# Rounding the feed-forward weights to −1, 0, +1: one chunk after another, or W1 and W2 side by side

## The chip, the cores and the metric

The kernel runs on the 8 cores of one Trainium2 chip. Each core takes one of the eight sequences of the batch and holds all weights in its own memory; the cores exchange nothing. The metric is the device time of the slowest core in microseconds (us).

The engines that appear below are PE (matrix multiplication), DVE and ACT (elementwise work), POOL and SP (here only issuers of DMAs). DMAs that POOL issues are the software_dynamic queue of the profile, those of SP the hardware_dynamic one. PE writes its results to PSUM; everything else lies in SBUF.

## The reference

One transformer layer over x of shape 8 x 4096 x 1024, with a layer norm before and after each half:

```python
def _quantize(W):
    gamma = jnp.mean(jnp.abs(W))
    return jnp.clip(jnp.round(W / (gamma + EPS)), -1.0, 1.0)

x = x + _layernorm(attention(_layernorm(x)))        # 16 heads of 64, causal
h = relu(_layernorm(x) @ _quantize(W1).T + b1)       # W1: 4096 x 1024
x = x + _layernorm(h @ _quantize(W2).T + b2)         # W2: 1024 x 4096
```

The two feed-forward matrices are rounded to −1, 0 or +1 after a division by the mean of their absolute values. An element becomes +1 where its scaled value exceeds 0.5, −1 where it is below −0.5, and 0 between.

## The kernel before

The program has three stages, with a barrier between one and the next at which every engine waits for the last work of all others.

1. **Attention.** It runs over two halves of the heads and eight groups of 512 rows. Beside it, W1 and W2 are read once in pieces of 128 x 1024 (list `gamma_chunks`, lines 323 to 352) to sum their absolute values. At the end two scale factors lie in `s_gs`: column 0 for W1, column 1 for W2.
2. **Rounding** (lines 637 to 696). W1 and W2, 16 MB of float32 each, are read again, rounded, and left in SBUF as bfloat16 in `s_w1qT` and `s_w2qT`. The projection `woT` is read here too, in one DMA by POOL that converts from float32 to bfloat16 on the way (the array holds 4 MB, 2 MB arrive).
3. **Projection and feed-forward**, over 32 tiles of 128 rows. PE works almost throughout.

Class `Sched` (lines 24 to 62) sets the order. The program is one list of operations; each engine runs its own in the order of that list. An operation waits for whatever last wrote what it reads, and for the readers and the writer of what it overwrites. It also follows, with a wait, an earlier operation of its own engine in such a case (PE alone is excepted). A DMA carries a key, and a DMA with the same key waits until the previous one with it has landed (lines 47 to 50).

In the rounding stage `quant_chunk` (lines 658 to 684) handles one chunk of 128 x 2048 floats, 1 MB. There are 32: 16 of W1, then 16 of W2. Even chunks are fetched by POOL into buffer 0, odd chunks by SP into buffer 1. On a chunk work, in this order: ACT `s_abs` = |w · scale| (L671) and `s_sg` = sign of w (L675), both from the staged chunk; DVE `s_msk` = `s_abs` > 0.5 (L678) and the product of `s_msk` and `s_sg` into the result (L681). All four kinds of buffers exist twice, one for even and one for odd chunks. The next DMA into a buffer waits until ACT has done `s_sg` of the chunk that lies in it.

Of the kernel before, what the change touches and what calls it, by code (L numbers as in the profile page):

```python
# [6 lines left out]
F32 = mybir.dt.float32  # L7
BF16 = mybir.dt.bfloat16
AF = mybir.ActivationFunctionType
ALU = mybir.AluOpType  # L10
AX = mybir.AxisListType

D = 1024
NH = 16
DH = 64
FF = 4096
# [118 lines left out]
def build_program(T=4096, debug=False):  # L135
    NT = T // 128
    NG = T // 512
    nc = bass.Bass("TRN2", target_bir_lowering=False)
    S = Sched()
# [3 lines left out]
    d_wkT = nc.dram_tensor("wkT", [D, D], F32, kind="ExternalInput").ap()  # L143
    d_wvT = nc.dram_tensor("wvT", [D, D], F32, kind="ExternalInput").ap()
    d_woT = nc.dram_tensor("woT", [D, D], F32, kind="ExternalInput").ap()
    d_w1T = nc.dram_tensor("w1T", [D, FF], F32, kind="ExternalInput").ap()
    d_w2T = nc.dram_tensor("w2T", [FF, D], F32, kind="ExternalInput").ap()
    d_bqT = nc.dram_tensor("bqT", [128, 8], F32, kind="ExternalInput").ap()
    d_bkT = nc.dram_tensor("bkT", [128, 8], F32, kind="ExternalInput").ap()
# [18 lines left out]
    with st:  # L168
# [23 lines left out]
        s_gs = st.enter_context(nc.sbuf_tensor("s_gs", [128, 2], F32))  # L192
# [58 lines left out]
        for nm, sb, pp, ppk in (("wq", s_wqT, pBA, "pBA"),  # L251
                                ("wk", s_wkT, pBB, "pBB")):
            for c in range(DC):
                S.add("ac", lambda e, c=c, sb=sb: e.activation(
                    s_sq[:], sb[:, c * D:(c + 1) * D], AF.Square),
                    reads=[(nm,)], writes=[("sq",)])
                for half in range(2):
# [4 lines left out]
                        reads=[("sq",), ("ones1",)], writes=[(ppk,)])  # L262
# [6 lines left out]
        with nc.sbuf_tensor("s_brow", [1, D], F32) as s_brow:  # L269
            for bi, dr in enumerate((d_bqr, d_bkr)):  # L270
                S.add("gp", lambda e, dr=dr: e.dma_start(s_brow[:], dr),
                      writes=[("brow",)], dma="brq")
                S.add("ac", lambda e: e.activation(
                    s_brow[:], s_brow[:], AF.Square),
                    reads=[("brow",)], writes=[("brow",)])
# [3 lines left out]
                    reads=[("brow",)], writes=[("nb",), ("brow",)])  # L279
        S.add("ac", lambda e: e.activation(  # L280
            s_nb[0:1, 0:64], s_nb[0:1, 0:64], AF.Ln),
            reads=[("nb",)], writes=[("nb",)])
        S.add("ac", lambda e: e.activation(
            s_nb[0:1, 0:64], s_nb[0:1, 0:64], AF.Exp, scale=0.5),
            reads=[("nb",)], writes=[("nb",)])
        S.add("dv", lambda e: e.tensor_scalar(
            s_nb[0:1, 0:32], s_nb[0:1, 0:32], 32.2, None, ALU.mult),
            reads=[("nb",)], writes=[("nb",)])
        S.add("dv", lambda e: e.tensor_add(
            s_nb[0:1, 0:32], s_nb[0:1, 0:32], s_nb[0:1, 32:64]),  # L290
            reads=[("nb",)], writes=[("nb",)])
        S.add("dv", lambda e: e.tensor_mul(
            s_nb[0:1, 0:16], s_nb[0:1, 0:16], s_nb[0:1, 16:32]),
            reads=[("nb",)], writes=[("nb",)])
# [5 lines left out]
            reads=[("nb",)], writes=[("nb",)])  # L300
        S.add("dv", lambda e: e.tensor_scalar(
            s_nb[0:1, 32:48], s_nb[0:1, 0:16], -1.0, None, ALU.mult),
            reads=[("nb",)], writes=[("nb",)])
# [3 lines left out]
            reads=[("nb",)], writes=[("nb",)])  # L307
        S.add("ac", lambda e: e.activation(
            s_nb[0:1, 56:64], s_nb[0:1, 48:56], AF.Exp, scale=-1.0),
            reads=[("nb",)], writes=[("nb",)])  # L310
        S.add("dv", lambda e: e.tensor_scalar(
            s_nb[0:1, 64:72], s_nb[0:1, 48:56], -1.0, None, ALU.mult),
            reads=[("nb",)], writes=[("nb",)])
        S.add("te", lambda e: e.matmul(
            pSC[:, 0:72], s_ones_rf[:], s_nb[0:1, 0:72], start=True, stop=True),
            reads=[("nb",), ("ones2",)], writes=[("pSC",)])
        S.add("dv", lambda e: e.tensor_copy(s_cneg[:, 0:72], pSC[:, 0:72]),
              reads=[("pSC",)], writes=[("cneg",)])
# [4 lines left out]
        gamma_chunks = []  # L323
        for half in range(2 * D // 128 // 2):
            pass
        for rc in range(8):
            for hh in range(4):
                gamma_chunks.append((d_w1T, rc, hh, 0))
        for rc in range(32):
            gamma_chunks.append((d_w2T, rc, None, 1))  # L330
        gamma_i = [0]
# [253 lines left out]
        for si, (p, g) in enumerate(seq):  # L585
# [27 lines left out]
            if p == 0 and g == NG - 1:  # L613
# [3 lines left out]
                    writes=[("pSC",)])  # L617
# [5 lines left out]
                    reads=[("gs",)], writes=[("gs",)])  # L623
# [3 lines left out]
                    writes=[("pSD",)])  # L627
                S.add("dv", lambda e: e.tensor_copy(s_gs[:], pSD[:, 0:2]),
                      reads=[("pSD",)], writes=[("gs",)])

        if debug:
# [10 lines left out]
        s_w1qT = cd.enter_context(nc.sbuf_tensor("s_w1qT", [128, DC * FF], BF16))  # L642
        s_w2qT = cd.enter_context(nc.sbuf_tensor("s_w2qT", [128, FC * D], BF16))
# [3 lines left out]

        cq = contextlib.ExitStack()
        s_wst = [cq.enter_context(nc.sbuf_tensor(f"s_wst{i}", [128, 2048], F32))
                 for i in range(2)]  # L650
        s_abs = [cq.enter_context(nc.sbuf_tensor(f"s_abs{i}", [128, 2048], F32))
                 for i in range(2)]
        s_sg = [cq.enter_context(nc.sbuf_tensor(f"s_sg{i}", [128, 2048], BF16))
                for i in range(2)]
        s_msk = [cq.enter_context(nc.sbuf_tensor(f"s_msk{i}", [128, 2048], BF16))
                 for i in range(2)]

        def quant_chunk(idx, dr, rc, hh, col, dst):
            b = idx % 2
            wkey = ("w1q",) if col == 0 else ("w2q",)  # L660
            if hh is None:
                src = dr.rearrange("(c p) d -> p c d", p=128)[
                    :, 2 * rc:2 * rc + 2, :]
                s_in = s_wst[b][:].rearrange("p (c d) -> p c d", c=2)
            else:
                src = dr[rc * 128:(rc + 1) * 128, hh * 2048:(hh + 1) * 2048]
                s_in = s_wst[b][:]
            S.add("gp" if b == 0 else "sp",
                  lambda e, src=src, s_in=s_in: e.dma_start(s_in, src),
                  writes=[("wst", b)], dma="wst%d" % b)  # L670
            S.add("ac", lambda e, b=b, col=col: e.activation(  # L671
                s_abs[b][:], s_wst[b][:], AF.Abs,
                scale=s_gs[:, col:col + 1]),
                reads=[("wst", b), ("gs",)], writes=[("abs", b)])
            S.add("ac", lambda e, b=b: e.activation(  # L675
                s_sg[b][:], s_wst[b][:], AF.Sign),
                reads=[("wst", b)], writes=[("sg", b)])
            S.add("dv", lambda e, b=b: e.tensor_scalar(  # L678
                s_msk[b][:], s_abs[b][:], 0.5, None, ALU.is_gt),
                reads=[("abs", b)], writes=[("msk", b)])  # L680
            S.add("dv", lambda e, b=b, dst=dst: e.tensor_mul(  # L681
                dst, s_msk[b][:], s_sg[b][:]),
                reads=[("msk", b), ("sg", b)], writes=wkey)

        qi = 0
        for rc in range(8):
            for hh in range(2):
                dst = s_w1qT[:, rc * FF + hh * 2048: rc * FF + (hh + 1) * 2048]
                quant_chunk(qi, d_w1T, rc, hh, 0, dst)
                qi += 1  # L690
        for rc in range(16):
            dst = s_w2qT[:, 2 * rc * D: 2 * (rc + 1) * D]
            quant_chunk(qi, d_w2T, rc, None, 1, dst)
            qi += 1
        cq.close()
        S.barrier("cd2")

# [194 lines left out]
def _host_inputs(L0_attn_x, Wq, bq, Wk, bk, Wv, bv, Wo, bo, W1, b1, W2, b2,  # L892
                 T=4096):
    f32 = np.float32
    import ml_dtypes
    tri = np.triu(np.ones((128, 128), np.float32)).astype(ml_dtypes.bfloat16)
    base = {
        "wqT": np.ascontiguousarray(np.asarray(Wq, f32).T),
        "wkT": np.ascontiguousarray(np.asarray(Wk, f32).T),
        "wvT": np.ascontiguousarray(np.asarray(Wv, f32).T),  # L900
        "woT": np.ascontiguousarray(np.asarray(Wo, f32).T),
        "w1T": np.ascontiguousarray(np.asarray(W1, f32).T),
        "w2T": np.ascontiguousarray(np.asarray(W2, f32).T),
        "bqT": np.ascontiguousarray(np.asarray(bq, f32).reshape(8, 128).T),
        "bkT": np.ascontiguousarray(np.asarray(bk, f32).reshape(8, 128).T),
        "b1T": np.ascontiguousarray(np.asarray(b1, f32).reshape(32, 128).T),
        "bqr": np.asarray(bq, f32).reshape(1, D),
        "bkr": np.asarray(bk, f32).reshape(1, D),
        "bvr": np.asarray(bv, f32).reshape(1, D),
        "bor": np.asarray(bo, f32).reshape(1, D),  # L910
        "b2r": np.asarray(b2, f32).reshape(1, D),
        "ident": np.eye(128, dtype=f32),
        "tri": tri,
    }
    xs = np.asarray(L0_attn_x, f32)
    return [dict(base, x=np.ascontiguousarray(xs[i])) for i in range(xs.shape[0])]
# [13 lines left out]
```

How the kernel before makes its waits and increments, by code:

```python
            def run(eng):  # L114
                clock = {}
                for op in engops:
                    for sname, val in sorted(op["waits"]):
                        if clock.get(sname, 0) < val:
                            eng.wait_ge(sems[sname], val)
                            clock[sname] = val
                    inst = op["fn"](eng)
                    if op["dma"] is not None:
                        inst.then_inc(sems["D" + str(op["dma"])], 16)
                    elif op["needed"]:
                        inst.then_inc(sems["E" + op["eng"]], 1)
```

## Time and profile before

| | us |
|---|---|
| median of 3 runs | 3401.21 (3400.05 to 3404.72) |
| profiled execution, device time | 3401.53 |
| profiled execution, span of its slowest core (core 7) | 3400.0 |
| spans of the eight cores | 3386.4 to 3400.0 |
| PE busy in the span | 2644.4 (78%) |
| ACT busy | 1927.2 (57%) |
| DVE busy | 958.5 (28%) |

The span runs from a core's first instruction to its last. The busy shares are means over all three stages, and the page's line of forty slices shows how unlike these are: in slices 23 and 24 (2040 to 2125 us) PE has 0, while the DMA engines are at 5 and 3 tenths.

### The profile page before, as it was taken

To read this page: it belongs to the slowest core of one execution; us is meant where nothing else is said; L and a number is where in the kernel's file an instruction comes from. 1 tells how busy PE (TensorE), PEld (TensorE's weight loads), DVE (VectorE), ACT (ScalarE), POOL (GpSimd) and SP (SyncE) were. 2 spreads that over 40 slices of the span, in tenths; PEclk is the share of its full clock that TensorE was granted. 3 is DMA by queue.
4 is the path that set the end of the run, shared out by engine and by line. 5 is a ranking of instruction groups with operands and counts; after the bars stand their busy time and mean duration, and the time that the engine had idled before them with its cause. 6 is when DMAs were issued, how large, how long until landed. Compare 5 with 4: busy or idle time off the path is not lost.

```text
span 3400.0 us, 42201 instructions; the slowest of 8 cores (3386.4 to 3400.0 us)
## 1 busy us (share of the span) xinstructions
PE 2644.4 (78%) x14120; PEld 1177.5 (35%) x14120; DVE 958.5 (28%) x1688; ACT 1927.2 (57%) x2711; POOL 115.5 (3%) x189
## 2 busy tenths in 40 slices
PE   2467787787888778889798820399998999999988
PEld 0233232222222333233232200155555555555554
DVE  1565424323120554233120025311122112112221
ACT  2135575676889367777879957444434333443442
POOL 0000000000000000000000000000000000000000
PEclk9878898798999889998999865699999999999999
DMA  5332202202000121001000045310001101000000
GB/s 100 108 110 81 80 7 77 79 5 77 6 28 4 33 56 32 14 22 30 18 4 4 5 125 205 136 32 32 32 32 38 44 32 44 32 32 32 32 32 20
DMA packets 47235, 162.25 MB, mean 48 GB/s; under 512 B 5936, under 2 KB 6064, under 8 KB 44976
## 3 DMA queue, kind: packets, MB, share of 16 engines
q0 software_dynamic: 24544, 83.91, 8.7%
q1 hardware_dynamic: 22480, 75.63, 6.8%
q8 instruction: 120, 1.97, 0.2%
q14 instruction: 91, 0.75, 0.1%
HBM read 142.75 MB, written 25.17 MB: 49 GB/s over the span
## 4 chain that ended last, share of the span: by engine, by line
PE 51%; ACT 21%; issue 10%; DMA 9%; DVE 8%; ACTq 1%; DVEq 0%; POOL 0%; POOLq 0%; PEldq 0%; SPq 0%
ACT s_PT L513 10%; PE pSA L822 7%; PE pSB L822 7%; PE pSA L478 5%; PE pSC L848 4%; PE pSD L848 4%; PE pSB L478 3%; PE pBA L502 3%; PE pBB L502 3%; ACT s_PT L520 2%; DMA s_gbuf<-w2T 2%; DMA s_gbuf<-w1T 2%; PE pBA L773 2%; DMA s_wst<-w1T 2%; PE pSD L446 2%
## 5 line engine op out<-in xcount | busy, mean ns | idle before, releaser
L513 ACT ACTIVATE s_PT<-pBA,s_cneg 128x1024 bf16<-128x1024 f32 x512 | 581.1, 1135 | 261.6 <-PE pBA L502 261.3
L513 ACT ACTIVATE s_PT<-pBB,s_cneg 128x1024 bf16<-128x1024 f32 x448 | 508.9, 1136 | 15.0 <-PE pBB L502 15.0
L502 PE MATMUL pBA<-s_QT,s_KT 64*128 64x512 bf16 x1152 | 243.3, 413 | 248.7 <-ACT s_PT L513 232.5
L478 PE MATMUL pSA<-s_PT,s_V 128*128 128x512 bf16 x960 | 404.1, 421 | 16.2 <-DVE s_PT L530 14.6
L478 PE MATMUL pSB<-s_PT,s_V 128*128 128x512 bf16 x960 | 399.8, 416 | 0.3
L822 PE MATMUL pSA<-s_ln3T,s_w1qT 128*128 128x256 bf16 x2048 | 264.6, 272 | 2.8 <-ACT s_hT L828 2.8
L822 PE MATMUL pSB<-s_ln3T,s_w1qT 128*128 128x256 bf16 x2048 | 264.7, 272 | 0.0
L530 DVE TENSOR_TENSOR s_PT<-s_PT,s_tri 128x256 bf16<-128x256 bf16 x256 | 74.1, 292 | 669.5 <-ACT s_PT L513 562.5
L502 PE MATMUL pBB<-s_QT,s_KT 64*128 64x512 bf16 x1152 | 243.1, 414 | 23.1 <-ACT s_PT L520 5.0
L725 ACT ACTIVATE s_rstdd<-s_st2d,s_eps 128x1 f32<-128x1 f32 x96 | 27.6, 288 | 386.6 <-DVE s_st2d L723 386.4
L848 PE MATMUL pSC<-s_w2qT,s_hT 128*128 128x512 bf16 x1024 | 237.8, 392 | 6.4 <-ACT s_hT L828 6.4
L502 PEld LDWEIGHTS pBA<-s_QT,s_KT 64*128 64x128 bf16 x1152 | 65.8, 94 | 496.6 <-issue 491.3
L848 PE MATMUL pSD<-s_w2qT,s_hT 128*128 128x512 bf16 x1024 | 226.6, 379 | 0.0
L828 ACT ACTIVATE s_hT<-pSA,s_b1T 128x256 bf16<-128x256 f32 x256 | 121.4, 474 | 184.4 <-PE pSA L822 184.4
L822 PEld LDWEIGHTS pSA<-s_ln3T,s_w1qT 128*128 128x128 bf16 x2048 | 183.0, 97 | 47.4 <-issue 3.1
L822 PEld LDWEIGHTS pSB<-s_ln3T,s_w1qT 128*128 128x128 bf16 x2048 | 183.1, 97 | 40.7
L478 PEld LDWEIGHTS pSA<-s_PT,s_V 128*128 128x128 bf16 x960 | 93.1, 97 | 266.0 <-issue 266.0
L828 ACT ACTIVATE s_hT<-pSB,s_b1T 128x256 bf16<-128x256 f32 x256 | 121.4, 474 | 102.0 <-PE pSB L822 102.0
L731 DVE TENSOR_SCALAR s_st2d<-s_st2d,s_rstdd 128x1 f32<-128x1 f32 x96 | 20.5, 214 | 538.4 <-ACT s_rstdd L728 538.4
L502 PEld LDWEIGHTS pBB<-s_QT,s_KT 64*128 64x128 bf16 x1152 | 65.3, 94 | 277.3 <-issue 277.3
L766 PE MATMUL pBA<-s_bo,s_ones_r 1*128 1x512 bf16 x32 | 12.9, 405 | 185.6 <-DVE s_w2qT L681 185.6
L848 PEld LDWEIGHTS pSC<-s_w2qT,s_hT 128*128 128x128 bf16 x1024 | 100.6, 101 | 139.4 <-issue 33.4
(144 smaller groups left out, 3093.8 us busy)
## 6 DMA issues: line engine op xcount, KB each, us to landing
s_xb<-x SPq DMA_DIRECT2D x64, 512.0 KB, 4.0
s_gbuf<-w1T POOLq DMA_DIRECT2D x32, 512.0 KB, 5.3
s_gbuf<-w2T POOLq DMA_DIRECT2D x32, 512.0 KB, 4.9
s_xb<-x POOLq DMA_DIRECT2D x32, 512.0 KB, 3.9
y<-s_outst SPq DMA_DIRECT2D x32, 512.0 KB, 3.0
OTS<-s_OTst POOLq DMA_DIRECT2D x64, 128.0 KB, 2.4
s_wst<-w1T SPq DMA_DIRECT2D x8, 1024.0 KB, 4.9
s_wst<-w1T POOLq DMA_DIRECT2D x8, 1024.0 KB, 5.3
```

The costliest lines, as they stand in the source:

```text
L446: S.add("te", lambda e, c=c, tl=tl, p=p, pp=pp: e.matmul(pp[:, 0:512], s_ln1T[:, c * 512 + tl * 128: c * 512 + tl * 128 + 128], s_wvT[:, c ...
L478: par=par, c=c: e.matmul(pOT[:, 0:512], vsl, s_PT[bb][:, par * 512:(par + 1) * 512], start=(c == 0), stop=(c == nchunks - 1)),
L502: qb=qb: e.matmul(pST[:, par * 512:(par + 1) * 512], s_KT[par * 64: par * 64 + 64, pr * T + c * 128: pr * T + (c + 1) * 128], s_QT[qb][par ...
L513: S.add("ac", lambda e, pST=pST, bb=bb, pg=pg: e.activation(s_PT[bb][:], pST[:], AF.Exp, bias=s_cneg[:, 48 + pg:49 + pg], scale=0.125), re ...
L520: lo=lo: e.activation(s_PT[bb][:, par * 512 + lo:(par + 1) * 512], pST[:, par * 512 + lo:(par + 1) * 512], AF.Exp, bias=s_cneg[:, 48 + pg: ...
L530: S.add("dv", lambda e, sl=sl, t2=t2: e.tensor_mul(sl, sl, t2), reads=[("PT", bb), ("tri",)], writes=[("PT", bb)])
L725: S.add("ac", lambda e, b=b: e.activation(s_rstdd[b][:], s_st2d[b][:, 1:2], AF.Ln, bias=s_eps[:]), reads=[("dst2", b), ("eps",)], writes=[ ...
L731: S.add("dv", lambda e, b=b: e.tensor_scalar(s_st2d[b][:, 0:1], s_st2d[b][:, 0:1], s_rstdd[b][:], -1.0, ALU.mult, ALU.mult), reads=[("dst2 ...
L773: e.matmul(pA[:, half * 512:(half + 1) * 512], s_otr[x4][:, c * 128:(c + 1) * 128], s_woT[:, c * D + half * 512: c * D + (half + 1) * 512] ...
L822: e.matmul(ph[:, 256:512], s_w1qT[:, c * FF + fc * 128: c * FF + (fc + 1) * 128], s_ln3T[:, c * 512 + wpar * 256: c * 512 + wpar * 256 + 256],
L828: S.add("ac", lambda e, ph=ph, fc=fc: e.activation(s_hT[:, fc * 256:(fc + 1) * 256], ph[:, 256:512], AF.Relu, bias=s_b1T[:, fc:fc + 1]), r ...
L848: e.matmul(pO[:, 0:512], s_hT[:, fc * 256 + tl * 128: fc * 256 + tl * 128 + 128], s_w2qT[:, fc * D + half * 512: fc * D + (half + 1) * 512 ...
```

## The change

The change touches the rounding stage, and how W1 lies in DRAM.

W1 is stored on the host as 16 blocks of 128 x 2048 that each lie contiguously (`w1Tp`), in place of a 1024 x 4096 array. The sums of absolute values in the attention stage read it as 32 pieces of 128 x 1024, as many as before, in another order.

The stage has 16 steps. Each rounds one chunk of W1 and one of W2, by two different recipes:

- `quant_w1`: POOL fetches the chunk, into buffers 0 and 1 in turn. ACT makes `s_abs` and `s_sg` as before, DVE compares and multiplies. `s_abs` and `s_sg` exist once, and the comparison writes its result over `s_abs`, in float32, where before it wrote bfloat16 into `s_msk`.
- `quant_w2`: SP fetches the chunk in two DMAs of 128 x 1024, into buffers 2 and 3 in turn. Both have the same key, so the second waits until the first has landed. ACT has no part. DVE makes `s_p2` = (w · scale > 0.5) and `s_m2` = (w · scale < −0.5), each in one instruction that takes the scale from a column of `s_gs` (a pointer scalar), and subtracts them.

The core of the diff:

```diff
@@ -143,7 +143,8 @@
-    d_w1T = nc.dram_tensor("w1T", [D, FF], F32, kind="ExternalInput").ap()
+    d_w1T = nc.dram_tensor("w1Tp", [16 * 128, 2048], F32,
+                           kind="ExternalInput").ap()
@@ -323,9 +324,9 @@
-        for rc in range(8):
-            for hh in range(4):
-                gamma_chunks.append((d_w1T, rc, hh, 0))
+        for cc in range(16):
+            for hh in range(2):
+                gamma_chunks.append((d_w1T, cc, hh, 0))
@@ -647,51 +648,53 @@
         s_wst = [cq.enter_context(nc.sbuf_tensor(f"s_wst{i}", [128, 2048], F32))
-                 for i in range(2)]
-        s_abs = [cq.enter_context(nc.sbuf_tensor(f"s_abs{i}", [128, 2048], F32))
-                 for i in range(2)]
...
+                 for i in range(4)]
+        s_abs = cq.enter_context(nc.sbuf_tensor("s_abs", [128, 2048], F32))
+        s_sg = cq.enter_context(nc.sbuf_tensor("s_sg", [128, 2048], BF16))
+        s_p2 = cq.enter_context(nc.sbuf_tensor("s_p2", [128, 2048], BF16))
+        s_m2 = cq.enter_context(nc.sbuf_tensor("s_m2", [128, 2048], BF16))
...
+        def quant_w1(step, dst):
+            b = step % 2
+            src = d_w1T[step * 128:(step + 1) * 128, :]
+            S.add("gp", lambda e, src=src, b=b: e.dma_start(s_wst[b][:], src),
                   writes=[("wst", b)], dma="wst%d" % b)
...
+            S.add("dv", lambda e: e.tensor_scalar(
+                s_abs[:], s_abs[:], 0.5, None, ALU.is_gt),
+                reads=[("abs",)], writes=[("abs",)])
+            S.add("dv", lambda e, dst=dst: e.tensor_mul(
+                dst, s_abs[:], s_sg[:]),
+                reads=[("abs",), ("sg",)], writes=[("w1q",)])
+
+        def quant_w2(step, dst):
+            b = 2 + step % 2
+            for j in range(2):
+                src = d_w2T[(2 * step + j) * 128:(2 * step + j + 1) * 128, :]
+                S.add("sp", lambda e, src=src, b=b, j=j: e.dma_start(
+                    s_wst[b][:, j * 1024:(j + 1) * 1024], src),
+                    writes=[("wst", b)], dma="wst%d" % b)
             S.add("dv", lambda e, b=b: e.tensor_scalar(
+                s_p2[:], s_wst[b][:], s_gs[:, 1:2], 0.5, ALU.mult, ALU.is_gt),
+                reads=[("wst", b), ("gs",)], writes=[("p2",)])
+            S.add("dv", lambda e, b=b: e.tensor_scalar(
+                s_m2[:], s_wst[b][:], s_gs[:, 1:2], -0.5, ALU.mult, ALU.is_lt),
+                reads=[("wst", b), ("gs",)], writes=[("m2",)])
+            S.add("dv", lambda e, dst=dst: e.tensor_sub(
+                dst, s_p2[:], s_m2[:]),
+                reads=[("p2",), ("m2",)], writes=[("w2q",)])
+
+        for step in range(16):
+            rc, hh = divmod(step, 2)
+            quant_w1(step, s_w1qT[:, rc * FF + hh * 2048:
+                                  rc * FF + (hh + 1) * 2048])
+            quant_w2(step, s_w2qT[:, 2 * step * D: 2 * (step + 1) * D])
```

What stands on DVE from the start of the rounding stage, before (Eac and Edv are waits for ACT and for DVE itself, Dwst waits for a DMA into that staging buffer):

```order
L678 TENSOR_SCALAR s_msk0<-s_abs0 128x2048 [waits Eac]
L681 TENSOR_TENSOR s_w1qT<-s_msk0,s_sg0 128x2048 [waits Eac,Edv]
L678 TENSOR_SCALAR s_msk1<-s_abs1 128x2048 [waits Eac]
L681 TENSOR_TENSOR s_w1qT<-s_msk1,s_sg1 128x2048 [waits Eac,Edv]
L681 TENSOR_TENSOR s_w2qT<-s_msk0,s_sg0 128x2048 [waits Eac,Edv]
```

And in the changed kernel:

```order
L669 TENSOR_SCALAR s_abs<-s_abs 128x2048 [waits Eac]
L672 TENSOR_TENSOR s_w1qT<-s_abs,s_sg 128x2048 [waits Eac,Edv]
L683 TENSOR_SCALAR s_p2<-s_wst2,s_gs 128x2048 [waits Dwst2]
L686 TENSOR_SCALAR s_m2<-s_wst2,s_gs 128x2048
L689 TENSOR_TENSOR s_w2qT<-s_p2,s_m2 128x2048 [waits Edv]
L683 TENSOR_SCALAR s_p2<-s_wst3,s_gs 128x2048 [waits Dwst3]
L686 TENSOR_SCALAR s_m2<-s_wst3,s_gs 128x2048
```

Two instructions for each of 32 chunks have become five for each of 16 steps; three of the five are for W2 and wait for a DMA, not for ACT.

What stands on SP and then on POOL at the same place, before (`wst` staged chunk, `woT` the projection):

```order
L669 DMA s_wst1<-w1T 128x2048
L669 DMA s_wst1<-w1T 128x2048 [waits Dwst1,Eac] x7
L669 DMA s_wst1<-w2T 128x2x1024 [waits Dwst1,Eac] x8
L196 DMA s_woT<-woT 128x8x1024
L669 DMA s_wst0<-w1T 128x2048
L669 DMA s_wst0<-w1T 128x2048 [waits Dwst0,Eac] x7
L669 DMA s_wst0<-w2T 128x2x1024 [waits Dwst0,Eac] x8
```

And in the changed kernel, SP first and then POOL:

```order
L680 DMA s_wst2<-w2T 128x1024
L680 DMA s_wst2<-w2T 128x1024 [waits Dwst2]
L680 DMA s_wst3<-w2T 128x1024
L680 DMA s_wst3<-w2T 128x1024 [waits Dwst3]
L680 DMA s_wst2<-w2T 128x1024 [waits Dwst2,Edv]
L680 DMA s_wst3<-w2T 128x1024 [waits Dwst3,Edv]
L197 DMA s_woT<-woT 128x8x1024
L660 DMA s_wst0<-w1Tp 128x2048
L660 DMA s_wst1<-w1Tp 128x2048
L660 DMA s_wst0<-w1Tp 128x2048 [waits Dwst0,Eac]
L660 DMA s_wst1<-w1Tp 128x2048 [waits Dwst1,Eac]
```

Each queue now has two buffers of its own. POOL's DMAs are released by ACT, SP's by DVE, and the first four of SP and the first two of POOL by no computation.

## Rows read from the trace of the kernel before

**Rows 1.** Busy time by stretch: attention, first fetch, rounding, feed-forward; core 7.
```profile
core 7: us, PE busy (x) PEld busy (x) DVE busy (x) ACT busy (x) POOL busy (x), PEclk, DMA share, GB/s
0.00:1988.50 1988.50, 1524.37 (x7080) 515.71 (x7080) 639.26 (x1176) 1335.39 (x1687) 87.80 (x140) 0.90 0.15 42
1988.50:2008.70 20.20, 0.00 (x0) 0.00 (x0) 0.00 (x0) 0.00 (x0) 1.45 (x2) 0.50 0.92 208
2008.70:2165.70 157.00, 0.00 (x0) 0.00 (x0) 78.49 (x64) 120.00 (x64) 9.35 (x15) 0.50 0.57 201
2165.70:3400.00 1234.30, 1120.03 (x7040) 661.77 (x7040) 240.76 (x448) 471.76 (x960) 16.93 (x32) 0.95 0.11 35
```

**Rows 2.** Timeline of PE: its first matmul after the rounding stage.
```profile
2166.10 0.58 PE L766 MATMUL pBA<-s_bo,s_ones_r 1*128 1x512 bf16 x1 [185.65 <-DVE s_w2qT L681]
```

**Rows 3.** Chain that ended last: start, length, what; first fetch and one pair.
```profile
1989.39 19.27 DMA s_wst<-w1T
...
2042.52 5.37 DMA s_wst<-w1T
...
2048.18 1.81 issue
2049.99 1.90 ACT s_sg L675
...
2051.93 0.50 issue
2052.43 5.16 DMA s_wst<-w1T
```

**Rows 4.** Timeline of ACT in the rounding stage: start, length, idle before.
```profile
2010.65 1.89 ACT L675 ACTIVATE s_sg<-s_wst 128x2048 bf16<-128x2048 f32 x1
...
2048.08 2.00 ACT L671 ACTIVATE s_abs<-s_wst,s_gs 128x2048 f32<-128x2048 f32 x1 [2.42 <-DMA s_wst<-w1T]
```

**Rows 5.** Timeline of DVE: the stage's first two instructions and its last.
```profile
2010.85 1.23 DVE L678 TENSOR_SCALAR s_msk<-s_abs 128x2048 bf16<-128x2048 f32 x1 [26.40 <-ACT s_abs L671]
2012.72 1.23 DVE L681 TENSOR_TENSOR s_w1qT<-s_msk,s_sg 128x2048 bf16<-128x2048 bf16 x1 [0.64 <-ACT s_sg L675]
...
2164.45 1.23 DVE L681 TENSOR_TENSOR s_w2qT<-s_msk,s_sg 128x2048 bf16<-128x2048 bf16 x1 [0.64 <-ACT s_sg L675]
```

**Rows 6.** Groups of DVE by form: count, busy us, mean ns of one, idle before.
```profile
L530 DVE TENSOR_TENSOR s_PT<-s_PT,s_tri 128x256 bf16<-128x256 bf16 x256 | 74.1, 292 | 669.5 <-ACT s_PT L513 562.5 <-ACT s_PT L520 106.2
...
L375 DVE TENSOR_SCALAR s_ln<-s_xb,s_st,s_rstd 128x1024 f32<-128x1024 f32 x64 | 52.0, 813 | 55.3 <-ACT s_rstd L372 55.3
...
L678 DVE TENSOR_SCALAR s_msk<-s_abs 128x2048 bf16<-128x2048 f32 x32 | 39.3, 1227 | 82.3 <-ACT s_abs L671 82.3
L858 DVE TENSOR_TENSOR s_outst<-s_outst,s_x 128x1024 f32<-128x1024 f32 x32 | 39.2, 1226 | 63.0 <-ACT s_outst L738 63.0
...
L681 DVE TENSOR_TENSOR s_w1qT<-s_msk,s_sg 128x2048 bf16<-128x2048 bf16 x16 | 19.6, 1226 | 10.2 <-ACT s_sg L675 10.2
```

**Rows 7.** Timeline of DVE in the third stage: three instructions in a row.
```profile
2183.39 0.21 DVE L731 TENSOR_SCALAR s_st2d<-s_st2d,s_rstdd 128x1 f32<-128x1 f32 x1 [0.86 <-ACT s_rstdd L728]
2183.52 1.29 DVE L719 BATCH_NORM_STATS2 s_st12d<-pBB 128x6 f32<-128x512 f32 x2
2184.91 0.21 DVE L723 BATCH_NORM_AGGREGATE s_st2d<-s_st12d 128x2 f32<-128x12 f32 x1
```

**Rows 8.** DMA issues: queue, count, KB each (as written), median us to landing.
```profile
s_xb<-x SPq DMA_DIRECT2D x64, 512.0 KB, 4.0
...
s_wst<-w1T SPq DMA_DIRECT2D x8, 1024.0 KB, 4.9
s_wst<-w1T POOLq DMA_DIRECT2D x8, 1024.0 KB, 5.3
...
s_woT<-woT POOLq DMA_DIRECT2D x1, 2048.0 KB, 17.7
```

**Rows 9.** Timeline of SP and POOL: the first fetch of SP, the second of POOL.
```profile
1987.97 0.33 SPq L669 DMA_DIRECT2D s_wst<-w1T  x1
2013.12 0.54 POOL L669 DMA_DIRECT2D s_wst<-w1T  x1 [23.16 <-ACT s_sg L675]
```

More of the change, by code:

```diff
@@ L649, in build_program @@
         s_wst = [cq.enter_context(nc.sbuf_tensor(f"s_wst{i}", [128, 2048], F32))
-                 for i in range(2)]
-        s_abs = [cq.enter_context(nc.sbuf_tensor(f"s_abs{i}", [128, 2048], F32))
-                 for i in range(2)]
[L653 to L669, printed above, removed]
+                 for i in range(4)]
@@ L670, in quant_chunk @@
                   writes=[("wst", b)], dma="wst%d" % b)
[L671 to L674, printed above, removed]
             S.add("ac", lambda e, b=b: e.activation(
-                s_sg[b][:], s_wst[b][:], AF.Sign),
-                reads=[("wst", b)], writes=[("sg", b)])
-            S.add("dv", lambda e, b=b: e.tensor_scalar(
-                s_msk[b][:], s_abs[b][:], 0.5, None, ALU.is_gt),
-                reads=[("abs", b)], writes=[("msk", b)])
@@ L681, in quant_chunk @@
[L681 to L694, printed above, removed]
+                s_abs[:], s_wst[b][:], AF.Abs,
@@ new lines, in quant_w1 @@
+                scale=s_gs[:, 0:1]),
+                reads=[("wst", b), ("gs",)], writes=[("abs",)])
+            S.add("ac", lambda e, b=b: e.activation(
+                s_sg[:], s_wst[b][:], AF.Sign),
+                reads=[("wst", b)], writes=[("sg",)])
+            S.add("dv", lambda e: e.tensor_scalar(
[4 more added lines that the diff above has]
+                reads=[("abs",), ("sg",)], writes=[("w1q",)])
@@ L901, in _host_inputs @@
         "woT": np.ascontiguousarray(np.asarray(Wo, f32).T),
-        "w1T": np.ascontiguousarray(np.asarray(W1, f32).T),
+        "w1Tp": np.ascontiguousarray(
+            np.asarray(W1, f32).T.reshape(8, 128, 2, 2048)
+            .transpose(0, 2, 1, 3).reshape(2048, 2048)),
         "w2T": np.ascontiguousarray(np.asarray(W2, f32).T),
```

## The prediction

> **What bounds the kernel now.** I read the busy time by stretch first [rows 1]. Between the attention stage and the feed-forward stage lie 177.2 us in which PE has not one instruction: 20.2 us in which only DMAs run, then 157.0 us of rounding. No engine fills the 157.0 us: ACT has 120.0, DVE 78.5, and the DMA engines are busy 0.57 of it. PE's first matmul behind it had waited 185.65 us, at last for DVE's product into `s_w2qT` [rows 2]. So every us taken from this stretch comes off the span, as long as what follows begins in the same way. The PE times on either side don't enter the sum.
>
> The chain of waits says why it is slow [rows 3]. It goes round once for two chunks: the fetch by POOL, 5.37 us; the two ACT instructions of that chunk, 1.81 (where the chain shows ACT's first instruction as "issue") and 1.90; 0.50 until POOL issues the next. From issue to issue that is 2052.43 − 2042.52 = 9.91 us. The timeline of ACT shows the same wait from the other side: 2.42 us idle, ended by the DMA [rows 4]. With one buffer for each queue, a fetch cannot start until ACT has read the chunk before it. Sixteen such rounds are the 157.0 us (9.81 each).
>
> **The change, part by part.** The sum is made against the profiled execution, 3401.53 us, with a span of 3400.0; the median of the runs is 3401.21, 0.3 lower.
>
> *The DMA wait goes.* Each queue gets two buffers, so a fetch has the time of two steps. What is late next is DVE, whose work grows from two instructions a chunk to five a step, for half as many steps.
>
> *The five instructions of a step,* from the groups by form [rows 6]:
> - The comparison of `s_abs`, 128x2048 float32: 1.23 us (L678). It now writes float32. L375 reads and writes float32, and 1024 elements take it 0.81 us, so writing it does not halve the rate.
> - The product of float32 `s_abs` with bfloat16 `s_sg`. No row has this size. L530 and L681 multiply bfloat16 only: 256 elements in 0.292 and 2048 in 1.226, hence 0.521 ns an element on 0.159 us fixed. L858 adds a float32 and a float16 operand: 1024 elements in 1.226. At twice the slope, 1.042 ns, 1024 would be 1.067 + 0.159 = 1.226, just that. So a float32 operand halves the rate, and the product takes 2.134 + 0.159 = 2.29. The other end is 1.23, the price of L681. I take 2.29, since L858 mixes types as this one does.
> - `s_p2` and `s_m2`, each with a pointer scalar. L375 has two pointer scalars and 0.813 us; 1024 elements at 0.521 ns would be 0.534 + 0.159 = 0.693, so one costs 0.06. That gives 1.227 + 0.06 = 1.29 each. The other end is half rate, 2.29 + 0.06 = 2.35. I take 1.29, by L375.
> - The difference of two bfloat16 tiles: 1.23, as L681.
>
> Between two DVE instructions, the second starts 0.10 after the end of the first where it waits for it, and 0.08 before that end where it doesn't (2183.60 to 2183.52; 2184.81 to 2184.91) [rows 7]. From start to start: comparison to product 1.33, product to `s_p2` 2.21, to `s_m2` 1.21, to the difference 1.39, to the next comparison 1.15. A step is **7.29 us**.
>
> *ACT beside it.* `s_abs` and `s_sg` exist once, so ACT starts the next chunk when the product is done. The first chunk of the present kernel shows how long it then needs: from the landing at 2008.66 (1989.39 + 19.27 [rows 3]) its `s_sg` ends at 2012.54 [rows 4], 3.88 later, and DVE goes on at 2012.72 [rows 5], 4.06 later. DVE itself comes to its next product 7.29 − 2.29 = 5.00 after the end of the last. ACT is ready 0.9 earlier. If the three W2 instructions were not there to cover it, ACT and the product would take 6.4 a step.
>
> *DMAs beside it.* POOL: a buffer is free when `s_sg` is done and wanted two steps later. Of 2 x 7.29 = 14.58 us, the present round spends 9.91 − 5.37 = 4.54 outside the fetch, which leaves 10.0 for a landing that takes 5.3 [rows 8]. SP: the two halves go one after the other. From the end of `s_m2` to the `s_p2` that wants the buffer again are 14.58 − 2.50 = 12.1 us; two halves at 4.0 (512 KB by SP [rows 8]) and two hand-overs of 0.5 (as POOL's [rows 3]) are 9.0. Together a step moves 2.10 MB. The stretch shows 201 GB/s at a share of 0.57 [rows 1], so 353 with full engines: 5.9 us a step. The opening stretch gives another rate: `woT` (4.19 MB read) and two chunks (2.10 MB) in 19.27 us, 326 GB/s, hence 6.4 a step. Both are under 7.29.
>
> *The start.* POOL's first fetch stands behind `woT` as before. SP has no wait for its first four halves, so by then it moves 2.10 MB where it moved 1.05. At 326 GB/s that delays the first chunk by up to 3.2 us; nothing is the other end, if SP's share had gone unused. I take 3.2, because the DMA engines are busy 0.92 of that stretch [rows 1].
>
> *W1 in blocks, and its other order in the sums:* as many DMAs, of the same bytes, as many instructions. I price it at nothing; the cover is the attention stage, where DMAs are busy 0.15 of the time [rows 1].
>
> *The sum,* from the landing of the first chunk. Product of step 0 starts at 4.06 and ends at 6.35. Fifteen more steps: 15 x 7.29 = 109.4. Behind the last product `s_p2`, `s_m2` and the difference, less the overlaps: 3.75. Together 119.5, and 122.7 with the later landing. At present it is 2165.68 [rows 5] − 2008.66 = 157.0. The gain is 34.3 us: 3401.5 − 34.3 = 3367.2, on the median 3366.9. Forecast **3367 us**.
>
> *A rule against this.* The row: POOL issued its second fetch at 2013.12, in the middle of a DVE product (2012.72 to 2013.95), and the issue took 0.54 us [rows 5, 9]; its landings with DVE busy half the time are 5.3 against 4.9 for SP [rows 8]. The Trainium skill, page SBUF — State Buffer, section "SBUF: two separate sides", says that DVE and GpSimd share a pair of ports, held by one of them for a whole instruction, so that a DMA issued by GpSimd starves while DVE runs certain instructions, single-input float32 ones among them. By it POOL's landings would grow by up to the length of one DVE instruction; under a slack of 4.7 that leaves the sum as it is, but a starved queue is a rival below. The trace so far shows 0.4 us at most.
>
> **The rivals.**
> - *POOL's queue starves (slower).* DVE now has hardly a gap, and POOL's descriptors come through late. The place is the landing of the W1 chunks. Two steps are then a landing plus 4.54. The gain of 34.3 is gone when a step takes 7.29 + 34.3/15 = 9.58, a landing of 14.6 us. If all took the longest landing in the trace, 19.3, a step would be 11.9 and the time 3367 + 15 x 4.6 = 3436. For it: DVE is busy throughout, where it was half. Against it: 0.54 us for an issue in the middle of a product.
> - *The pointer-scalar comparisons run at half rate (no change).* A step grows by 2 x 1.06 = 2.12, sixteen of them by 33.9: 3401. For it: no row has a comparison with a pointer. Against it: L375.
> - *The transfers bind after all (less gain).* All eight cores fetch at once, without pauses. With the mean of 326 and 201 GB/s, 264, a step takes 7.94, and the time is 3367 + 15 x 0.65 = 3377. The chain of two halves reaches the same: it binds where a half takes over 5.5 us, and at 6.0 a step is (13.0 + 2.5)/2 = 7.75. For it: halves that share the engines with a W1 chunk take longer than 4.0. Against it: the two rates above.
> - *The mixed product runs at full rate (more gain).* A step is 6.22 and the last product also shorter: 16 x 1.07 = 17, hence 3350. For it: only the other end of the bound. Against it: L858.
>
> **How the numbers follow.** Forecast 0.70, with an own range of 3360 to 3375 (landing of the first chunk 0 to 3 us off; gaps between DVE instructions off by 0.3 a step). Transfers bind 0.12; full rate 0.05; no change 0.06; starved queue 0.07. The range from 3350 to 3388 takes in the forecast, most of the third rival and the fourth. A difference of 0.2%, about 7 us, is what a measurement of this kernel can tell from none. Faster: 0.70 + 0.12 + 0.05 = 0.87; same 0.06; slower 0.07.
>
> **What would show it.** In the changed trace, the stretch without PE lasts about 143 us in place of 177, DVE is busy nearly all of the rounding, and its products start 7.3 us apart. The mixed product takes 2.29 us and each pointer comparison 1.29. ACT is idle before each `s_abs`, and the releaser is DVE, not a DMA. The first chunk lands about 22.5 us after its issue. It is wrong if ACT or DVE is still released by DMAs in most steps, if POOL's landings exceed 10 us, or if the third stage changes by more than a few us.

## The result, and the profile after

The changed kernel takes 3372.14 us (median of 13 runs), the kernel before 3402.56 in runs on the same chips: a ratio of 0.9922 (95% interval 0.9902 to 0.9942), that is 27 us less, 20 to 33. The forecast was 3367 us, with a range of 3350 to 3388.

Ratios leave out runs in which one die was over 1% longer at a lower granted clock; the profiled execution of the changed kernel is such a run (0.848 against 0.899), so its rows are read from core 7, on the undisturbed die. Its span is 3362.4 us. The busy time by stretch, in the columns of [rows 1]; the stretches are the first fetch, the rounding and the feed-forward:

```profile
core 7: us, PE busy (x) PEld busy (x) DVE busy (x) ACT busy (x) POOL busy (x), PEclk, DMA share, GB/s
1982.20:2007.70 25.50, 0.00 (x0) 0.00 (x0) 0.00 (x0) 0.00 (x0) 1.10 (x3) 0.50 1.00 225
2007.70:2126.70 119.00, 0.00 (x0) 0.00 (x0) 112.84 (x80) 60.82 (x32) 7.41 (x14) 0.50 0.79 251
2126.70:3362.40 1235.70, 1121.89 (x7040) 662.41 (x7040) 240.77 (x448) 471.72 (x960) 16.90 (x32) 0.95 0.11 35
```

The rounding has gone from 157.0 us to 119.0, and it now has an engine that fills it: DVE, 112.8 of 119.0. The fetch ahead of it has grown from 20.2 to 25.5 us, and the feed-forward behind it takes 1235.7 us, where it took 1234.3 [rows 1]. PE's first matmul behind it waits 153.75 us, where it was 185.65 [rows 2]:

```profile
2127.02 0.58 PE L769 MATMUL pBA<-s_bo,s_ones_r 1*128 1x512 bf16 x1 [153.75 <-DVE s_w2qT L689]
```

The timeline of DVE on the same core: start, length, instruction, and in brackets idle time before it, if any. The first step, the start of the second, and the last instruction:

```profile
2009.89 1.23 DVE L669 TENSOR_SCALAR s_abs<-s_abs 128x2048 f32<-128x2048 f32 x1 [32.62 <-ACT s_abs L662]
2011.75 2.29 DVE L672 TENSOR_TENSOR s_w1qT<-s_abs,s_sg 128x2048 bf16<-128x2048 f32 x1 [0.64 <-ACT s_sg L666]
2013.96 1.28 DVE L683 TENSOR_SCALAR s_p<-s_wst,s_gs 128x2048 bf16<-128x2048 f32 x1
2015.16 1.28 DVE L686 TENSOR_SCALAR s_m<-s_wst,s_gs 128x2048 bf16<-128x2048 f32 x1
2016.55 1.22 DVE L689 TENSOR_TENSOR s_w2qT<-s_p,s_m 128x2048 bf16<-128x2048 bf16 x1
2017.69 1.22 DVE L669 TENSOR_SCALAR s_abs<-s_abs 128x2048 f32<-128x2048 f32 x1
2019.01 2.29 DVE L672 TENSOR_TENSOR s_w1qT<-s_abs,s_sg 128x2048 bf16<-128x2048 f32 x1
...
2125.37 1.22 DVE L689 TENSOR_TENSOR s_w2qT<-s_p,s_m 128x2048 bf16<-128x2048 bf16 x1
```

From product to product are 7.26 us, and behind the second row no row of the stage has a bracket. ACT's timeline shows the other side. Where it was released by a DMA [rows 4], it is now released by DVE's product:

```profile
2021.40 2.00 ACT L662 ACTIVATE s_abs<-s_wst,s_gs 128x2048 f32<-128x2048 f32 x1 [3.45 <-DVE s_w1qT L672]
```

The chain of waits has one long DMA piece left, the first fetch; it was 19.27 us [rows 3]:

```profile
1982.20 25.49 DMA s_wst<-w1Tp
```

And the landing times between 2020 and 2110 us (issues, KB each, median us to landing; compare [rows 8]):

```profile
s_wst<-w2T SPq DMA_DIRECT2D x25, 512.0 KB, 5.3
s_wst<-w1Tp POOLq DMA_DIRECT2D x12, 1024.0 KB, 7.4
```

Cores start the stage at different times (12 us apart before the change), so I compare runs by two times that each core's own timeline gives: from SP's first fetch of a chunk to ACT's first `s_abs` ("first chunk"), and from there to the end of DVE's last instruction ("rounding"). Means over the eight cores for all runs of this study, but over cores 4 to 7 for the changed kernel. Each mean is from one execution of its kernel:

| run | first chunk | rounding | together (range) | ratio of times to before |
|---|---|---|---|---|
| before | 20.6 | 157.7 | 178.3 (175.9 to 181.9) | 1 |
| changed | 27.4 | 118.8 | 146.2 (145.8 to 146.6) | 0.9922 (0.9902 to 0.9942) |
| E1 buffers only | 23.3 | 119.7 | 143.0 (139.8 to 146.0) | 0.9904 (0.9885 to 0.9923) |
| E2 recipes only | 21.4 | 158.0 | 179.4 (175.2 to 189.9) | 1.0020 (1.0007 to 1.0033) |
| E3 woT in pieces | 7.4 | 126.7 | 134.1 (126.4 to 147.0) | 0.9880 (0.9856 to 0.9905) |
| E4 bf16 comparison | 25.0 | 120.3 | 145.3 (141.1 to 150.3) | 0.9893 (0.9866 to 0.9920) |
| E5 E4, W2 in one DMA | 23.8 | 104.9 | 128.7 (125.7 to 132.7) | 0.9873 (0.9844 to 0.9901) |
| E6 all three | 10.6 | 112.7 | 123.3 (121.0 to 126.6) | 0.9849 (0.9821 to 0.9878) |
| E7 W2's second fetch later | 23.1 | 118.9 | 142.0 (139.9 to 143.4) | 0.9899 (0.9866 to 0.9932) |
| E8 E3, W2 in one DMA | 11.5 | 118.8 | 130.3 (128.1 to 132.5) | 0.9878 (0.9801 to 0.9955) |
| E9 both second fetches later | 22.2 | 122.3 | 144.5 (141.6 to 146.9) | one run: 3372.63 against 3404.53 us |

### The profile page after: what moved, and what is told of

The parts are those of the page before. It is cut to its first block, busy times and chain, and to the rows that moved or that the text cites. A ratio compares the mean times of both kernels' runs of the same rounds, so it can differ in the third digit from the quotient of the medians.

```text
span 3530.8 us, 42099 instructions; the slowest of 8 cores (3362.4 to 3530.8 us)
## 1 busy us (share of the span) xinstructions
PE 2829.6 (80%) x14120; PEld 1266.6 (36%) x14120; DVE 993.7 (28%) x1704; ACT 1869.2 (53%) x2679; POOL 114.7 (3%) x189
## 4 chain that ended last, share of the span: by engine, by line
PE 59%; ACT 17%; issue 9%; DVE 8%; DMA 6%; ACTq 1%; DVEq 0%; POOL 0%; POOLq 0%; PEldq 0%; SPq 0%
ACT s_PT L514 9%; PE pSC L851 8%; PE pSA L825 7%; PE pSB L825 7%; PE pSD L851 7%; PE pSA L479 4%; PE pSB L479 3%; PE pBA L503 3%; PE pBB L503 3%; DMA s_gbuf<-w2T 2%; ACT s_PT L521 2%; PE pBA L776 2%; PE pBB L776 2%; PE pSD L429 2%; DMA s_gbuf<-w1Tp 2%
## 5 line engine op out<-in xcount | busy, mean ns | idle before, releaser
L825 PE MATMUL pSA<-s_ln3T,s_w1qT 128*128 128x256 bf16 x2048 | 305.7, 300 | 2.5 <-ACT s_hT L831 2.5
L825 PE MATMUL pSB<-s_ln3T,s_w1qT 128*128 128x256 bf16 x2048 | 305.7, 300 | 0.0
L851 PE MATMUL pSC<-s_w2qT,s_hT 128*128 128x512 bf16 x1024 | 284.8, 448 | 5.8 <-ACT s_hT L831 5.8
L851 PE MATMUL pSD<-s_w2qT,s_hT 128*128 128x512 bf16 x1024 | 268.5, 429 | 0.0
L825 PEld LDWEIGHTS pSA<-s_ln3T,s_w1qT 128*128 128x128 bf16 x2048 | 216.2, 107 | 52.1 <-issue 6.1
L825 PEld LDWEIGHTS pSB<-s_ln3T,s_w1qT 128*128 128x128 bf16 x2048 | 216.4, 107 | 45.4
L851 PEld LDWEIGHTS pSC<-s_w2qT,s_hT 128*128 128x128 bf16 x1024 | 111.1, 111 | 173.4 <-issue 160.9
L851 PEld LDWEIGHTS pSD<-s_w2qT,s_hT 128*128 128x128 bf16 x1024 | 106.8, 107 | 152.1 <-issue 138.3
```

The costliest lines, as they stand in the source:

```text
L825: e.matmul(ph[:, 256:512], s_w1qT[:, c * FF + fc * 128: c * FF + (fc + 1) * 128], s_ln3T[:, c * 512 + wpar * 256: c * 512 + wpar * 256 + 256],
L851: e.matmul(pO[:, 0:512], s_hT[:, fc * 256 + tl * 128: fc * 256 + tl * 128 + 128], s_w2qT[:, fc * D + half * 512: fc * D + (half + 1) * 512 ...
```

## The experiments

**E1: only the staging buffers.** Is it the second buffer, or is it that W2 no longer passes through ACT? The edit is made to the kernel before; `s_abs` and `s_msk` exist once in it, to make room.

```diff
         s_wst = [cq.enter_context(nc.sbuf_tensor(f"s_wst{i}", [128, 2048], F32))
-                 for i in range(2)]
+                 for i in range(4)]
...
             b = idx % 2
+            q = idx % 4
...
-                  writes=[("wst", b)], dma="wst%d" % b)
+                  writes=[("wst", q)], dma="wst%d" % q)
```

> The kernel before with one edit: four staging buffers, two for each queue (s_abs and s_msk exist once to make room; recipes, order of the chunks and W1's layout stay). Theory A, the gain of the change is the second staging buffer, which lets a fetch run beside the rounding: ACT becomes the bound with 3.70 us a chunk, 32 chunks are 118 us, and with the later first landing (27 us after SP's first issue, as in the changed kernel) the time is about 3373 us, as good as the whole change. Theory B, the gain is that W2 no longer passes through ACT: ACT keeps its 64 instructions of 1.9 to 2.0 us, and the time stays above 3390.

Measured: 3371.58 to 3373.87 us in the three runs of the ratio, which is 0.9904. ACT's timeline (core 3) shows the bound: behind its first instruction no row of the stage has a bracket.

```profile
2053.55 1.89 ACT L674 ACTIVATE s_sg<-s_wst 128x2048 bf16<-128x2048 f32 x1
2055.35 1.99 ACT L670 ACTIVATE s_abs<-s_wst,s_gs 128x2048 f32<-128x2048 f32 x1
2057.25 1.89 ACT L674 ACTIVATE s_sg<-s_wst 128x2048 bf16<-128x2048 f32 x1
2059.05 1.99 ACT L670 ACTIVATE s_abs<-s_wst,s_gs 128x2048 f32<-128x2048 f32 x1
```

A chunk takes 3.70 us, two chunks 7.40, against 7.26 for a step of the changed kernel. The buffers alone give what the whole change gives, as theory A had it. That the two agree so well is in part chance: E1 is bound by ACT and the changed kernel by DVE, and these two prices happen to lie close.

**E2: only the recipes.** The counterpart, made to the changed kernel; W2's chunk comes in one DMA here.

```diff
-            b = step % 2
+            b = 0
...
-            b = 2 + step % 2
+            b = 1
...
```

> The changed kernel with one staging buffer for each queue (and W2's chunk in one DMA, as before the change, so that SP's two halves in a row don't become a bound of their own). Theory A: a step is again a fetch by POOL plus 4.5 us, some 9.9 us, products are 9.9 us apart and the time is 3400 to 3408 us; the new recipe for W2 gives nothing by itself. Theory B: steps of about 7.5 us and about 3375.

Measured: a ratio of 1.0020; nothing is gained, and 7 us are lost. In the mean of the cores of the profiled execution only 1.1 of them are in the stage; the feed-forward behind it took 1239.7 us, where it took 1233.8. ACT, then POOL, on core 7:

```profile
2055.64 2.00 ACT L662 ACTIVATE s_abs<-s_wst,s_gs 128x2048 f32<-128x2048 f32 x1 [5.79 <-DMA s_wst<-w1Tp]
...
2065.24 2.00 ACT L662 ACTIVATE s_abs<-s_wst,s_gs 128x2048 f32<-128x2048 f32 x1 [5.80 <-DMA s_wst<-w1Tp]
```

```profile
2050.41 0.53 POOL L660 DMA_DIRECT2D s_wst<-w1Tp  x1 [9.33 <-ACT s_sg L666]
2059.99 0.53 POOL L660 DMA_DIRECT2D s_wst<-w1Tp  x1 [9.06 <-ACT s_sg L666]
```

The round is 9.6 us, fetch and ACT in turn, as it was. ACT has half the work and only waits longer for the DMA. On six cores the rounding is 155 to 156 us; on two it is 166 and 167, which I did not follow up.

**E3: woT in pieces.** What does the queue behind `woT` cost?

```diff
-        dma("gp", s_woT[:].rearrange("p (c d) -> p c d", c=DC),
-            d_woT.rearrange("(c p) d -> p c d", p=128), "wo", writes=[("wo",)])
...
+            if step % 2 == 1:
+                c = step // 2
+                dma("gp", s_woT[:, c * D:(c + 1) * D],
+                    d_woT[c * 128:(c + 1) * 128, :], "wo", writes=[("wo",)])
```

> The changed kernel with woT fetched in eight pieces of 128 x 1024, one behind POOL's fetch of every odd step, in place of one DMA ahead of all. If the 26.9 us until the first chunk lands are the queue behind woT, the first chunk lands 6 to 9 us after SP's first issue, steps stay at 7.26, and the time falls by 18 to 20 to about 3353 us. If the DMA engines are so full that woT's 4.19 MB cost the same wherever they go, the steps grow by 1.2 us on average and the time stays within 4 of 3372.

Measured: the first chunk came 20.0 us earlier, but the time fell only to a ratio of 0.9880. Cores 2, 3, 6 and 7 rounded in 120 to 121 us; cores 1 and 4 took 138 to 139. What they waited for, from the waits of core 1 (total, times, longest):

```profile
DVE s_p L681 <- DMA s_wst<-w2T: 19.4, 8, 7.0
```

That is W2, whose two halves come one after the other. Neither expectation had this; E8 takes it up.

**E4: the comparison in bfloat16.** Does a cheaper step shorten the stage?

```diff
-                s_abs[:], s_abs[:], 0.5, None, ALU.is_gt),
+                s_m2[:], s_abs[:], 0.5, None, ALU.is_gt),
...
```

> The changed kernel with the comparison of s_abs written as bfloat16 into s_m2 (free at that point) in place of float32 into s_abs, so that the product has two bfloat16 operands. If DVE is the only bound of a step, the product falls from 2.29 to 1.23 us, two pairs get a wait of 0.18 more, a step is 6.4 us and the time falls by about 14 to 3358 us. If the fetches bind just below 7.26, steps come out at 6.9 or more, ACT or DVE are released by DMAs, and the time is 3364 or more.

Measured: the product fell to 1.23 us, but the rounding stayed at 120.3 and the ratio is 0.9893. DVE now shows waits of this kind, 15.0 us in nine steps on core 0 and 11.8 to 20.1 on the eight cores:

```profile
2045.89 1.22 DVE L672 TENSOR_TENSOR s_w1qT<-s_m,s_sg 128x2048 bf16<-128x2048 bf16 x1
2050.78 1.29 DVE L683 TENSOR_SCALAR s_p<-s_wst,s_gs 128x2048 bf16<-128x2048 f32 x1 [3.66 <-DMA s_wst<-w2T]
```

The transfers bind, as the second reading had it, and what DVE waits for behind the first step is W2, not W1.

**E5 and E8: W2 in one DMA.** Is it the latency of two fetches in a row, or the rate of the DMA engines? The edit, on top of E4 and of E3:

```diff
-            for j in range(2):
-                src = d_w2T[(2 * step + j) * 128:(2 * step + j + 1) * 128, :]
...
+            src = d_w2T.rearrange("(c p) d -> p c d", p=128)[
+                :, 2 * step:2 * step + 2, :]
...
```

> The run with the bfloat16 comparison, and W2's chunk in one DMA of 1 MB in place of two halves in a row. In that run DVE waited 15 us in all for W2, in 9 of 16 steps. If those waits are the latency of two fetches in a row, they go, steps are 6.4 us throughout, the stage is 15 us shorter and the time is 3350 to 3356. If they are the rate of the DMA engines (2.10 MB a step, at most 353 GB/s, 5.9 us, or 326 and 6.4), the waits stay within 4 us of 15 and the time stays at 3364 to 3370.

> The run with woT in pieces, and W2's chunk in one DMA in place of two halves in a row. In that run the slower cores waited 10 to 19 us for W2 and the fastest 1. Latency reading: the waits go on all cores, steps stay at 7.26 us, the stage is 127 us on each core and the time 3353. Rate reading: the slower cores keep most of their waits and the time stays at 3362 to 3368.

Measured: E5 rounds in 104.7 to 105.6 us on every core, E8 in 118.8 on every core. DVE's waits for W2 fall to under 1 us on every core. In E8, what ACT waits for (core 1) is DVE alone, but for the first fetch. In E5 a step is 6.38 us (core 0), DVE does not wait between steps, and the DMA engines moved 287 GB/s. ACT is released there by W1's landing in 13 steps and by the first fetch (26.1 us). The row of E8, then that of E5, and E5's timeline and busy time:

```profile
ACT s_abs L660 <- DVE s_w1qT L670: 50.9, 15, 3.5
```

```profile
ACT s_abs L662 <- DMA s_wst<-w1Tp: 60.8, 14, 26.1
```

```profile
2061.78 1.22 DVE L672 TENSOR_TENSOR s_w1qT<-s_m,s_sg 128x2048 bf16<-128x2048 bf16 x1
2062.92 1.28 DVE L683 TENSOR_SCALAR s_p<-s_wst,s_gs 128x2048 bf16<-128x2048 f32 x1
2064.11 1.28 DVE L686 TENSOR_SCALAR s_m<-s_wst,s_gs 128x2048 bf16<-128x2048 f32 x1
2065.50 1.23 DVE L689 TENSOR_TENSOR s_w2qT<-s_p,s_m 128x2048 bf16<-128x2048 bf16 x1
2066.83 1.23 DVE L669 TENSOR_SCALAR s_m<-s_abs 128x2048 bf16<-128x2048 f32 x1
2068.16 1.22 DVE L672 TENSOR_TENSOR s_w1qT<-s_m,s_sg 128x2048 bf16<-128x2048 bf16 x1
```

```profile
2001.00:2105.00 104.00, 0.00 (x0) 0.00 (x0) 97.10 (x80) 60.05 (x32) 11.96 (x14) 0.50 0.84 287
```

So the latency reading holds for the rounding of both runs. E5 stands close to the next edge: two steps of 6.38 us, less the 4.54 that the prediction counts outside the fetch, leave 8.2 for a landing of W1, and the median landing took 8.2.

The times gained less than expected. E5's three runs of the ratio took 3357.98 to 3363.01 us, not 3350 to 3356, although its stage is 17 us shorter than E4's, where 15 was expected; in its profiled execution the cores began the stage 4.1 us later in the mean than E4's. In E8 the first chunk came at 11.5 us, 4.1 later than in E3, so that its stage is 130.3 us and not 127; its three runs, 3355.70 to 3367.93 us, spread over both readings, and its stage says more.

**E6: all three.** The candidate for a better version.

> A candidate for the best version: the changed kernel with woT in pieces, the comparison as bfloat16, and W2's chunk in one DMA. By the latency reading: first chunk 8 us after SP's first issue, steps of 6.4 to 6.8 us with woT's 0.26 MB more a step, a stage of 115 to 120 us, and 3341 to 3348 us. By the rate reading: 37.7 MB read at 326 GB/s are 116 us and at 293 (the opening stretch of the changed kernel) 129, so a stage of 125 to 135, and 3352 to 3362.

Measured: 3350.64 to 3354.57 us in the three runs of the ratio, which is 0.9849 (0.9821 to 0.9878). Its interval lies wholly below that of the changed kernel (0.9902 to 0.9942), so it beats both. Its stage, 123.3 us, came out between the readings; its times lie about the lower end of the rate reading's 3352 to 3362. Its rounding is 7.8 us longer than E5's, and DVE waits for W2 again (core 2; then the landings and the busy time of its rounding):

```profile
ACT s_abs L660 <- DMA s_wst<-w1Tp: 59.0, 14, 17.9
...
DVE s_p L681 <- DMA s_wst<-w2T: 7.3, 5, 2.3
```

```profile
s_wst<-w1Tp POOLq DMA_DIRECT2D x14, 1024.0 KB, 9.8
s_wst<-w2T SPq DMA_DIRECT2D x14, 1024.0 KB, 11.0
```

```profile
2005.00:2119.00 114.00, 0.00 (x0) 0.00 (x0) 97.59 (x80) 60.71 (x32) 13.62 (x21) 0.50 0.91 285
```

ACT's waits for W1 are not new: behind the first fetch they are 41.1 us, in E5 34.7. The landings are: in E5 they were 8.2 and 7.3 us (core 0). With the DMA engines busy 0.91, `woT` beside the chunks costs steps: about 8 of the 13 us by which the first chunk comes earlier than in E5 are lost again there.

**E7 and E9: the first chunk.** It came 6.8 us later than before, where the forecast had 3.2. E7 makes SP's second chunk wait for ACT's `s_abs` of step 0; E9 adds the same wait on POOL.

```diff
-                    writes=[("wst", b)], dma="wst%d" % b)
+                    writes=[("wst", b)], dma="wst%d" % b,
+                    extra_deps=(ac_abs[0],) if step == 1 else ())
...
```

> The changed kernel, with SP's second W2 chunk held back until ACT has made s_abs of the first W1 chunk (one wait more on SP, nothing else). If the first W1 chunk is late because SP's second megabyte shares the DMA engines with woT, it lands 3 to 5 us earlier, 22 to 24 us after SP's first issue in place of 26.9, the second W2 chunk still comes in time, and the time falls by 3 to 4. If it is late because of POOL's own second W1 fetch behind it, the landing stays at 26 to 27.

> The run with SP's second W2 chunk held back, and POOL's second W1 chunk held back by the same wait. Mean over the cores, the first W1 chunk lands 20.6 us after SP's first issue in the kernel before, 26.2 in the changed one and 23.1 with SP's chunk held back. If POOL's second fetch, queued behind the first, has the other 2.5 us, the landing comes to 20 to 21 us; the second W1 chunk then comes late once, by 1 to 3 us. If the 2.5 us belong to something else (the first W2 chunk as two DMAs), the landing stays at 22.5 to 23.5.

Measured: 23.1 us with W2's second chunk held back, and 22.2 with W1's as well, which lies between the readings of the second expectation. (Its 26.2 is the changed kernel's mean over all eight cores; 27.4 is that of cores 4 to 7.) Against 27.4, SP's second megabyte has 4.3 us of the 6.8, and POOL's second fetch 0.9. But the table has other runs to set beside these. E4 starts just as the changed kernel does and has 25.0, and against that E7 gains only 1.9. E5 differs from E4 at the start only in that each W2 chunk comes in one DMA, and has 23.8; E1, in which SP and POOL fetch as much as early, again in DMAs of 1 MB, has 23.3, as good as E7. So how much belongs to the second megabyte, how much to its coming in halves, and how much to when the cores start is not shown: the cores of one execution lie up to 7 us apart (E5, 21.0 to 28.0). E9 pays for its wait: its second W1 chunk comes late, and the rounding grows by 3.4 us. The times themselves don't tell: E7's ratio, 0.9899, has an interval that overlaps that of the changed kernel.

## Why the prediction came out right, step by step

- *The bound.* Right: a round of fetch and ACT in turn. E2 keeps this round under the new recipes and W1's blocks, and has the old time. E1 breaks this round under the old recipes and the old layout, and has the new time.
- *The step,* 7.29 us: 7.26 measured. The product takes 2.29 as taken from the slope; a pointer comparison 1.28, where 1.29 was said. Both rivals on these prices are out.
- *ACT ready 0.9 early:* it is, and each `s_abs` waits for DVE (3.45 us in the row above).
- *The transfers.* They don't bind at 7.26, so the forecast holds, but by less than its text had it. A half of W2 was put at 4.0 us and takes 5.3; its limit was 5.5. E3 and E4 fell over just this edge. "The transfers bind after all" was a rival with the right place: the chain of two halves (E5, E8), not the rate.
- *The starved queue.* Out: POOL's landings are 7.4 us, under the 10.0 that the step allows, and E5 with still fewer gaps has steps without a wait on DVE.
- *The start.* This term was mis-sized: 3.2 us forecast, 6.8 measured, and 4.4 in E4, which starts in the same way. Holding back the named cause, SP's second megabyte, gives back 1.9 to 4.3 of it (E7). The forecast left out POOL's second fetch in the same queue, 0.9 (E9), and the two halves. How the term divides stays open.
- *The sum.* The stage fell by 32.1 us (178.3 to 146.2), forecast 34.3. The start took 3.6 more than forecast; the shorter steps gave back 0.6, and the old rounding was 0.7 longer in the mean of the cores than on the profiled one. The feed-forward, which the sum took as unchanged, was 3.9 longer on cores 4 to 7 (1237.7 us in the mean, before 1233.8), and the stage began 2.3 earlier (1979.9 against 1982.2): 32.1 + 2.3 − 3.9 is 30.5, and 30.4 lie between the medians. The ratio gives 27; two runs of 3391.4 and 3406.2 us weigh in it, where the other ten lie between 3367.77 and 3373.80.
- *The feed-forward.* The prediction named a change of more than a few us as a sign of being wrong, and 3.9 is near that. E1, E3, E7 (cores 4 to 7), E8 and E9 have 1237.1 to 1237.8 as well. E1 shows that neither the new recipes nor W1's blocks are needed for it, and E2, with 1239.7, that the second buffer isn't either. E4, E5 and E6, in which the comparison writes bfloat16, have 1234.3 to 1235.6. What it is stays open.

## What to carry to other kernels

When a stage fills no engine, look in the chain for a fetch and its reader in turn, and try the second buffer by itself before any new recipe: here it gave the whole gain, and moving work between engines gave none until the fetch was out of the round. Once the round is broken, ask by what margin each transfer makes its slot with the engines loaded, not idle: two fetches in a row had 0.2 us to spare, and of the next two improvements one lost 8 of its 20 us to them (E3) and the other all that it had to give (E4).

## What the runs showed of the hardware

In E5, POOL's DMA issues take longer where they meet a comparison on DVE. POOL, then DVE, on core 0:

```profile
2034.88 1.36 POOL L660 DMA_DIRECT2D s_wst<-w1Tp  x1 [6.39 <-ACT s_sg L666]
2041.67 0.96 POOL L660 DMA_DIRECT2D s_wst<-w1Tp  x1 [5.42 <-ACT s_sg L666]
```

```profile
2034.90 1.23 DVE L669 TENSOR_SCALAR s_m<-s_abs 128x2048 bf16<-128x2048 f32 x1
...
2041.29 1.23 DVE L669 TENSOR_SCALAR s_m<-s_abs 128x2048 bf16<-128x2048 f32 x1
```

Both issues end 0.11 us after the comparison does (2036.24 and 2036.13; 2042.63 and 2042.52), whenever they began. Of 14 issues in that stretch eight end so and take 0.89 to 1.36 us; the five that meet only instructions with two SBUF tiles, and one in the last 0.4 us of a comparison, take 0.53, as in the changed kernel. The Trainium skill, page SBUF — State Buffer, section "SBUF: two separate sides", says that GpSimd (POOL) is locked out of a port pair that it shares with DVE, and cannot write a DMA's descriptors, while DVE runs a two-port operation; a float32 copy within SBUF is the case that it names. These rows agree, with a float32 comparison in the copy's place: the delay is 0.83 us at most, under the length of one comparison, and DVE does not wait for it.
